# Graph network on one core: gathers without an index bound, and a row sum that reads its product from PSUM

### What is the reference?

```python
def _graph_conv(x, src, dst, out_norm_src, in_norm_dst, W, b):
    xn = x * out_norm_src[:, None]
    msg = xn[src]
    agg = jax.ops.segment_sum(msg, dst, num_segments=N_NODES)
    agg = agg * in_norm_dst[:, None]
    return agg @ W + b
...
h = jax.nn.relu(_graph_conv(x, edge_src, edge_dst, src_norm, dst_norm, W1, b1))
h = jax.nn.relu(_graph_conv(h, edge_src, edge_dst, src_norm, dst_norm, W2, b2))
...
x = _layernorm(x + _L0_gnn_ref(x, src, dst, ...), axis=-1)
x = _layernorm(x + _L1_gnn_ref(x, edge_attr_32, edge_index, ...), axis=-1)
```

### What was edited?

Two things are changed. The main gathers no longer pass `bounds_check` and `oob_is_err`; the scatters and the gathers of the repair keep theirs. In the second convolution ScalarE's maximum with zero and the buffer `u2` are left out, and VectorE's sum takes the maximum itself, with the product in PSUM as its first operand. The next chunk's product then waits for that sum (`gc_y`) and not for ScalarE (`gc_relu`). The first convolution keeps ScalarE's maximum.

```diff
                     pool.indirect_dma_start(out=to(c % 2, t)[:, 0:width], out_offset=None, in_=table,
                                             in_offset=bass.IndirectOffsetOnAxis(ap=idx[:, c * T + t:c * T + t + 1], axis=0),
-                                            bounds_check=bound, oob_is_err=False).then_inc(ld["got" if phase == 0 else "gat"][c % 2], 16)
+                                            ).then_inc(ld["got" if phase == 0 else "gat"][c % 2], 16)
...
             def multiply_rows(s):
                 pe.wait_ge(S["gc_zTc"], s.n)
-                need(pe, S["gc_relu"], s.n - 1)
+                if s.r == 0:
+                    need(pe, S["gc_relu"], s.n - 1)
+                else:
+                    need(pe, S["gc_y"], s.c)
                 pair_products(mmz, zT, 3 + s.r, S["gc_mm"])
...
-                if e.r == 0:
-                    need(act, ld["st_hn"][e.b], 16 * e.h)
-                    act.activation(flat(hnew[e.b]), mmz[:, 0:HC], ACT.Relu).then_inc(S["gc_relu"], 1)
-                else:
-                    need(act, S["gc_y"], e.c)
-                    act.activation(flat(u2), mmz[:, 0:HC], ACT.Relu).then_inc(S["gc_relu"], 1)
+                need(act, ld["st_hn"][e.b], 16 * e.h)
+                act.activation(flat(hnew[e.b]), mmz[:, 0:HC], ACT.Relu).then_inc(S["gc_relu"], 1)
...
             def row_y(e):
                 if e.edges:
-                    v.wait_ge(S["gc_relu"], e.n)
+                    v.wait_ge(S["gc_mm"], e.n)
                     v.wait_ge(ld["ld_hrow"][e.b], 16 * (e.h - PAIRS + 1))
                     need(v, LS["LE"]["LE_centred"], e.c)
-                    v.tensor_tensor(u3[:, :, :], mem(u2[:, :, :], True), hrow[e.b][:, :, :], ALU.add).then_inc(S["gc_y"], 1)
+                    v.scalar_tensor_tensor(out=u3[:, :, :], in0=mem(mmz[:, 0:HC].rearrange("p (t f) -> p t f", f=D), True), scalar=0.0,
+                                           in1=hrow[e.b][:, :, :], op0=ALU.max, op1=ALU.add).then_inc(S["gc_y"], 1)
```

More of the change, by code:

```diff
@@ L1040, in gc_step_second @@
                 x1_squares(s)
-                gc_relu(p0)
                 x1_std(s)
@@ L1054, in _ @@
             e, e2 = Step(1, QUADS, 0, 1), Step(1, QUADS, 0, 2)
-            gc_relu(e)
             row_squares(e2)
```

### Where does the old version spend its time?

One profiled execution on the slowest core, in us unless ns is written; L12 is line 12 of the kernel. 1 busy time (PEld: TensorE's weight loads), 2 busy tenths in 40 slices (PEclk: granted clock), 3 DMA queues, 4 the chain that ended last, 5 costly groups with the idle time before them and its releaser, 6 DMA issues.

```text
span 4314.4 us, 70691 instructions
## 1 busy us (share of the span) xinstructions
PE 2668.3 (62%) x14011; PEld 2215.2 (51%) x14011; DVE 3022.1 (70%) x7236; ACT 2215.0 (51%) x7192; POOL 3177.3 (74%) x2791
## 2 busy tenths in 40 slices
PE   7992004888868778767777747787844444344432
PEld 2331004777757667646767647676733434343432
DVE  8997014898879999967787768887865555545454
ACT  6882003677657788754444424444434444444443
POOL 8886467777768778757777757777747777777775
PEclk9996556899877888876566656556555555555555
DMA  4349975666646566544444424444422222223221
GB/s 79 79 82 66 69 97 138 187 198 195 186 149 187 185 191 190 183 131 121 127 131 124 129 86 129 130 124 132 124 78 83 73 83 72 83 72 83 72 83 40
DMA packets 528079, 514.66 MB, mean 119 GB/s; under 512 B 276930, under 2 KB 419057, under 8 KB 527986
## 3 DMA queue, kind: packets, MB, share of 16 engines
q1 hardware_dynamic: 338738, 422.65, 31.8%
q0 software_dynamic: 88720, 89.48, 11.5%
q10 hardware_dynamic: 100528, 1.64, 4.3%
HBM read 218.37 MB, written 324.76 MB: 126 GB/s over the span
## 4 chain that ended last, share of the span: by engine, by line
POOL 33%; issue 28%; DVE 3%; DMA 3%; PE 2%; POOLq 1%; ACT 1%; DVEq 0%; SPq 0%; ACTq 0%
POOL gs L585 27%; POOL out L662 6%; DMA gs<-tab,gi 2%; PE ps L761 1%; PE ps L753 1%; POOLq L585 1%; DMA gs<-tab_h,gi 0%; PE ps L769 0%; ACT degrees_or_dense L887 0%; POOLq L662 0%; DVE aux_or_rows L1758 0%; DVE fsc L1270 0%; PE ps L844 0%; DVE fsel L1269 0%; DVE fbm L1338 0%
## 5 line engine op out<-in xcount | busy, mean ns | idle before, releaser
L585 POOL DMA_INDIRECT gs<-tab,gi x1176 | 1365.0, 1161 | 390.5 <-issue 365.3
L761 PE MATMUL ps<-ident,gs 128*128 128x128 f32 (+1 forms) x672 | 168.4, 400 | 875.8 <-DMA gs<-tab,gi 875.4
L585 POOL DMA_INDIRECT x1b<-in_x,stage_i x392 | 466.1, 1189 | 198.4 <-issue 129.2
L769 PEld LDWEIGHTS ps<-wpair,degrees_or_dense 128*128 128x128 f32 (+1 forms) x3584 | 571.5, 213 | 69.7 <-issue 13.4
L769 PE MATMUL ps<-wpair,degrees_or_dense 128*128 128x128 f32 (+1 forms) x3584 | 596.4, 302 | 0.0
L585 POOL DMA_INDIRECT gs<-tab_h,gi x392 | 497.9, 1270 | 128.1 <-issue 127.2
L761 PEld LDWEIGHTS ps<-ident,gs 128*128 128x128 f32 (+1 forms) x672 | 103.6, 191 | 933.9 <-issue 933.7
L887 ACT ACTIVATE degrees_or_dense<-degrees_or_dense 128x64 f32<-128x64 f32 x1568 | 377.9, 244 | 324.3 <-DVE degrees_or_dense L1782 194.6
L585 POOL DMA_INDIRECT gs<-ext,stage_i x392 | 425.3, 1085 | 124.9 <-issue 123.4
L753 PE MATMUL ps<-wkv,kvin 97*128 97x128 f32 x2352 | 516.6, 409 | 0.1
L753 PE MATMUL ps<-wqs,hdT 65*128 65x128 f32 x2352 | 504.5, 401 | 2.6 <-ACT hdT L1084 2.2
(11 more groups left out here) (287 smaller groups left out, 5999.1 us busy)
## 6 DMA issues: line engine op xcount, KB each, us to landing
tab<-nodes_or_dense SPq DMA_DIRECT2D x336, 224.0 KB, 2.5
agg_blk<-aggF SPq DMA_DIRECT2D x280, 256.0 KB
hd_blk<-hd SPq DMA_DIRECT2D x168, 256.0 KB
tab<-aux_or_rows SPq DMA_DIRECT2D x168, 224.0 KB
hrow<-tab SPq DMA_DIRECT2D x168, 224.0 KB
ext<-in_x SPq DMA_DIRECT2D x56, 448.0 KB
xin<-in_x SPq DMA_DIRECT2D x112, 224.0 KB, 3.0
out<-ehots_or_sums_and_output SPq DMA_DIRECT2D x112, 224.0 KB
```

The lines of the kernel that those rows point to most:

```text
L585: pool.indirect_dma_start(out=to(c % 2, t)[:, 0:width], out_offset=None, in_=table, in_offset=bass.IndirectOffsetOnAxis(ap=idx[:, c * T + ...
L761: m = pe.transpose(to[0:w * D, t // 2 * P:(t // 2 + 1) * P], tiles(t, w), ident[:, :])
L769: m = pe.matmul(to[:, t * D:t * D + w], lhs[0:w, t // 2 * P:(t // 2 + 1) * P], wpair[k][0:w, 0:w], start=False, stop=t + 2 >= T, skip_grou ...
```

### What were the times without the change?

| | |
|---|---|
| time, median of 3 runs | 4342.18 us (4337.96 to 4347.77) |
| profiled execution: time, span | 4316.45 us, 4314.4 us |
| GpSimd (POOL) busy | 3177.3 us (74%), 2791 instructions |
| VectorE (DVE) busy | 3022.1 us (70%) |
| TensorE (PE) busy | 2668.3 us (62%) |
| ScalarE (ACT) busy | 2215.0 us (51%) |
| chain that ended last, by engine | POOL 33%, issue 28%, DVE 3%, DMA 3%, PE 2% |
| chain that ended last, by line | POOL gs L585 27%, POOL out L662 6%, DMA gs<-tab,gi 2% |

### What was expected?

The prediction took GpSimd's 2352 main gathers to bound nearly the whole kernel. The bound's 68 us, with moves and the second part at zero, gave 4342 - 68 = 4274 us, between 4090 and 4345 us.

### Did it help?

New time over old: 0.9681, so faster.

The changed kernel took 4201.47 us (median of 4 runs, 4198.01 to 4203.23) against 4340.07 us before (4 runs, 4330.73 to 4347.77): a ratio of 0.9681, 95% interval 0.966 to 0.9701. That is 139 us, where 68 were forecast.

A forecast was written before the change was run, and what follows sets the result against it.

The forecast's parts named there:

- the size of the bound: Main gathers on GpSimd: index comparison guessed at the register move's size, 0.03 us each; 2352 x 0.029 = 68 us.
- the right side: Whole kernel: faster by over 0.2%, chance 0.64; within 0.2%, 0.24; slower, 0.12.
- The other price that the prediction weighed: Main gathers: a tenth of the 1.3 us between starts, 2352 x 0.13 = 306 us, less what VectorE takes back.
- the count: GpSimd's 2352 main gathers hardly ever wait for another engine, so a saving per gather counts some 2350 times.
- cost of the moves: Sequencer: one 29 ns register move per gather runs ahead of the gathers, so its removal alone frees nothing.
- The second part of the change: Second convolution: takes 56 x 0.52 = 29 us from ScalarE, which sets nothing there; counted as zero.
- way to slower: Second convolution: bound free, PSUM sum 0.1 us longer per chunk, product held 0.2 us; 4359 us; slower had chance 0.12.

### Why the prediction had the cause and missed its size

**The cause, as measured.** The gain comes from the dropped index bound, which costs 54 ns inside each main gather on GpSimd: the shortest takes 992 ns with it and 938 ns without. GpSimd's gathers set the pace from the first convolution on, and there the 1960 gathers lost 116 us of busy time: 1960 x 0.054 = 106 us by the bound, and the rest as 32 fewer of them were stretched beyond their shortest time. The traces show 110.5 us from the first gather of that convolution to the end (3634.9 to 3524.4 us). With the bound dropped alone that time was 3523.0 and, in a second run, 3518.8 us; with only the sum changed it was 3640.3 us, and the whole kernel stayed at 0.9992 of before (0.9977 to 1.0008). Of the 139 us between the timed runs another 4 us lie ahead of the first convolution in the two traces; the last 24 are no effect of the change that any trace shows.

**The step that failed: the size of the bound.** The prediction said GpSimd bounds nearly the whole kernel and that what comes off one gather comes off some 2350 times, which gave the right side. It then put the comparison of an index with its bound, as a guess, at the size of the register move, 0.029 us, and got 68 us. The measured term is 0.054 us, nearly double. Nothing in the trace of before tied the two: the move is a row of the sequencer, the price lies in the duration of the gather. No row could have given the 54 ns, since every indirect transfer there carried a bound. That the 54 ns are the comparison itself is not shown; the runs show that they go with the bound and not with the move. The other price that the prediction weighed, a tenth of 1.3 us for each gather and 306 us in all, is ruled out by the same 54 ns.

The Trainium skill, "DMA: Bandwidth & Descriptors", section "SWDGE vs HWDGE vs iDMA", says that for a transfer issued from GpSimd a program on its cores computes the descriptors. This trace agrees, in that the gather's own time on GpSimd fell by 54 ns while the "issue" time before the gathers stayed (745 and 750 us).

**A second step, smaller: the count.** Not all 2352 gathers gave their part to the end, as the prediction had it, and GpSimd did wait. From 28 to 353 us a gather of the first pass started every 1.66 us before and after, two rounds of VectorE's 0.83 us, with 196 gathers in that stretch in both traces; nearly all of them end within 25 ns of the end of one of VectorE's operations. So a gather's end went with VectorE there and not with its own work; no run changed VectorE's operations to try it. In the rest of the first pass the gathers were shorter, but GpSimd's waits for the stores of the rows just gathered were 69.2 us before and 71.8 us after. The start of the kernel up to the first convolution gained 4 us, where 392 x 0.054 = 21 would follow from the count. The Trainium skill, "SBUF — State Buffer", section "SBUF: two separate sides", says that GpSimd can't write its descriptors while certain operations of VectorE hold a port the two share. The trace agrees as far as the rhythm goes; which port it was, no run here shows.

**What held.** No cost of the moves can be measured, as was argued from their running up to 15 us ahead of the gathers: with the bounds held in registers and 2349 moves fewer the time was 1.0012 of before (0.9992 to 1.0032). The second part of the change, the sum that reads its product from PSUM, changed no time that can be measured, though it spares ScalarE 56 operations of 0.52 us; ScalarE's busy time fell by 15.7 us, not by the 29 us of their sum. The prediction's way to slower, a sum from PSUM longer by 0.1 us, didn't come: the sum took 573 ns in the median before and 572 ns from PSUM. A part in the gain of the second convolution seemed likely from the two first traces (its gathers' mean fell by 79 ns, and the pass from 663.9 to 633.3 us); it took 639.4 and 638.9 us with the bound dropped alone, and 636.5 and 640.6 us in two further traces with both parts, so that fell too.

**What stays open.** The first comparison gave 139 us, of which 14 to 25 us did not come back and count as chance: repeated, the changed kernel was 125 us faster in one comparison (4213.8 against 4339.2 us) and 114 us in another (4233.3 against 4347.71 us). The traces place a difference of this size ahead of the first convolution, which begins anywhere from 675.5 to 708.3 us in eight executions, with and without the bound. It goes with GpSimd's waits for the stores of the rows just gathered (`xd_rows<-x1b`): 69 to 72 us in the three executions that began there by 682.1 us, 86 us in the two at 688.7 and 690.0, 96 to 98 us in the three from 702.2 us on. Most of those waits fall behind 440 us, in a stretch in which the DMA engines are busy throughout: their share in the profile is 1.45 to 1.59 from 440 to 560 us in all eight. That stretch is longer in the late starters: from 560 to 600 us the share was 0.64 to 0.68 in the three early executions, 1.19 and 1.22 in the two between, and 1.48 to 1.54 in the three late ones. That the timed runs of before were late starters in the first comparison is likely, since all four (4330.73 us and up) lie above its profiled run (4316.45 us), but they have no trace; and why a start is late was not tried. What stretches about half of the gathers behind the first pass was not tried either.

### What carries over to other kernels?

Where one engine issues thousands of instructions back to back, count them, and ask of every option on the instruction what it costs inside the engine: here an index bound was 54 ns of 992, and dropping it took 2.6 to 3.2% off the kernel. It can go only where the indices are in range by construction; the scatters kept theirs here. Look for stretches in which another engine paces the instruction before multiplying by the whole count, and compare two traces from a point behind the stretch that wanders.

### What had not been expected of the hardware

From 28 to 353 us the length of a gather was locked to VectorE's rhythm: 1.66 us from one start to the next for two rounds of 0.83 us, unchanged when the shortest gather became 54 ns shorter. And a register move per gather, 2352 of them, was hidden: without them the time was 1.0012 of before (0.9992 to 1.0032). Near the end the sequencer is seen to run ahead of GpSimd: the last move for a gather in the kernel before was made at 4227.8 us, and the last gather began at 4242.8 us.
